# Fewer warm-up matmuls, and the first weight chunk loaded and rounded in two halves

### What is the reference?

```python
z_l, z_g, v = h @ W_lang.T, h @ W_grav.T, h @ W_V.T
zn  = z_l / norm(z_l)
A_l = relu(zn @ zn.T) * not_eye
A_g = exp(-dist2(z_g) / (2 * sigma**2)) * not_eye
K   = w * rows_to_one(A_l * adj) + (1 - w) * rows_to_one(A_g * adj)
x   = layernorm(x + (K @ v) @ W_O.T)
x   = layernorm(x + (adj * adj) @ x + bias)
```

### What was edited?

The eleven warm-up matmuls become eight. Chunk 0 of `lang` is loaded by two DMAs of 256 columns each, with a semaphore each, and VectorE rounds it in two instructions, the second of them behind the low part of the input chunk. TensorE takes the two output column groups of the first half (high-high, then high-low), and then those of the second half. The third pass, the other chunks and the arithmetic stay.

```diff
-WARM_UP = 11
+WARM_UP = 8
...
-        lang_loaded = [sem(f"lang_loaded{c}") for c in range(DC)]
+        lang_loaded_half = [sem(f"lang_loaded_half{h}") for h in range(2)]
+        lang_loaded = [None] + [sem(f"lang_loaded{c}") for c in range(1, DC)]
...
             sp.dma_start(hT_raw0[:, 0, :], xT[0, 0]).then_inc(hT0_loaded[0], 16)
-            sp.dma_start(lang_raw[:, 0, :], w_langT[0:PART, :]).then_inc(lang_loaded[0], 16)
+            half = DIM // 2
+            for h in range(2):
+                sp.dma_start(lang_raw[:, 0, h * half:(h + 1) * half], w_langT[0:PART, h * half:(h + 1) * half])\
+                    .then_inc(lang_loaded_half[h], 16)
             load_grav(0)
...
-                pe.wait_ge(lang_hi_ready, 1)
                 pe.wait_ge(split_hi, HT0_HI[0])
-                for j in range(DC):
-                    pe.matmul(fill_bank(j), lang_hi[:, 0, column(j)], hT_hi[0][:, 0, :], start=True, stop=False)
-                pe.wait_ge(split_lo, HT0_LO_FIRST)
-                for j in range(DC):
-                    pe.matmul(fill_bank(j), lang_hi[:, 0, column(j)], hT_lo[0][:, 0, :], start=False, stop=False)
+                for h in range(2):
+                    pe.wait_ge(lang_hi_ready, h + 1)
+                    for j in (2 * h, 2 * h + 1):
+                        pe.matmul(fill_bank(j), lang_hi[:, 0, column(j)], hT_hi[0][:, 0, :], start=True, stop=False)
+                    pe.wait_ge(split_lo, HT0_LO_FIRST)
+                    for j in (2 * h, 2 * h + 1):
+                        pe.matmul(fill_bank(j), lang_hi[:, 0, column(j)], hT_lo[0][:, 0, :], start=False, stop=False)
                 pe.wait_ge(split_lo, LANG_LO_FIRST)
...
-                    pe.wait_ge(lang_hi_ready, k + 1)
+                    pe.wait_ge(lang_hi_ready, k + 2)
...
+            def lang_high_part(h):
+
+                part = slice(h * DIM // 2, (h + 1) * DIM // 2)
+                dve.wait_ge(lang_loaded_half[h], 16)
+                dve.tensor_copy(lang_hi[:, 0, part], lang_raw[:, 0, part]).then_inc(lang_hi_ready, 1)
+
             def lang_low(c):
-                dve.wait_ge(lang_hi_ready, c + 1)
+                dve.wait_ge(lang_hi_ready, c + 2)
...
-            lang_high(0)
+            lang_high_part(0)
             split(hT_raw0, hT_hi[0], hT_lo[0], 0, HT0_HI[0])
+            lang_high_part(1)
             lang_low(0)
```

### What did one profiled run look like?

How to read it: one execution, slowest core, us unless ns; L and a number is a source line. 1 busy time by engine, 2 the same in 40 slices (tenths; PEclk the granted TensorE clock), 3 DMA queues, 4 the chain that set the end, 5 groups by cost and what they waited for, 6 DMA issues and landing times.

```text
span 121.2 us, 1784 instructions; the slowest of 8 cores (120.0 to 121.2 us)
## 1 busy us (share of the span) xinstructions
PE 114.5 (94%) x678; PEld 89.0 (73%) x678; DVE 50.0 (41%) x136; ACT 55.7 (46%) x112; POOL 33.2 (27%) x71
## 2 busy tenths in 40 slices
PE   6999999999999999999999999999999999999730
PEld 6978888888889888888888988888758468374100
DVE  0548930000001950000005995884067095197851
ACT  4232663754100586316111024794129848477670
POOL 1000075758000095004400030000024036063970
PEclk9999888888888888888888888888888888888886
DMA  4899999998600000000000000000000004004035
GB/s 101 192 291 326 311 318 307 279 293 201 264 0 5 0 0 0 0 0 3 5 0 0 5 3 0 0 0 0 0 0 0 5 0 151 24 0 173 0 135 211
DMA packets 5960, 10.92 MB, mean 90 GB/s; under 512 B 576, under 2 KB 704, under 8 KB 5952
## 3 DMA queue, kind: packets, MB, share of 16 engines
q1 hardware_dynamic: 5808, 10.55, 29.0%
q10 hardware_dynamic: 144, 0.26, 0.6%
HBM read 8.72 MB, written 2.10 MB: 89 GB/s over the span
## 4 chain that ended last, share of the span: by engine, by line
PE 91%; POOL 4%; DVE 1%; issue 1%; POOLq 1%
PE ring L316 7%; PE gram L294 7%; PE ring L276 7%; PE ring L278 7%; PE ring L277 7%; PE ring L318 7%; PE ring L317 7%; PE ring L385 4%; PE ring L325 4%; PE ring L258 4%; PE ring L260 3%; PE ring L259 3%; PE gram L277 3%; PE ring L377 3%; PE gram L276 3%; PE ring L378 3%
## 5 line engine op out<-in xcount | busy, mean ns | idle before, releaser
L316 PE MATMUL ring<-lang_hi,hT_hi 128*128 128x512 f32 x32 | 14.2, 444 | 0.0
L317 PE MATMUL ring<-lang_lo,hT_hi 128*128 128x512 f32 x32 | 13.9, 433 | 0.0
L318 PE MATMUL ring<-lang_hi,hT_lo 128*128 128x512 f32 x32 | 13.9, 433 | 0.0
L436 ACT ACTIVATE zT<-ring 128x512 f32<-128x512 f32 x12 | 6.7, 599 | 11.8 <-PE ring L278 9.4
L635 DVE TENSOR_TENSOR lang_lo<-ring,lang_hi 128x512 fp32r<-128x512 f32 x4 | 2.7, 682 | 21.8 <-ACT lang_hi L436 21.8
L780 DVE BATCH_NORM_STATS2 st<-ring 128x6 f32<-128x512 f32 x8 | 5.5, 690 | 13.0 <-PE ring L325 13.0
L660 DVE TENSOR_TENSOR D<-gram,small_in 128x256 f32<-128x256 f32 x4 | 1.6, 419 | 22.0 <-PE gram L294 22.0
L940 POOL TENSOR_TENSOR neg_m<-zero_eps,mv 128x1 f32<-128x1 f32 x11 | 2.6, 237 | 27.4 <-DVE mv L788 27.4
L316 PEld LDWEIGHTS ring<-lang_hi,hT_hi 128*128 128x128 f32 x32 | 7.0, 218 | 4.3 <-issue 2.0
L456 ACT ACTIVATE scale_cols<-scale_turned 32x128 f32<-32x128 f32 x16 | 4.9, 306 | 9.8 <-DVE scale_turned L669 9.5
L294 PEld LDWEIGHTS gram<-zT 128*64 128x64 f32 x256 | 8.7, 155 | 0.8 <-issue 0.8
(11 more groups left out here) (106 smaller groups left out, 261.0 us busy)
## 6 DMA issues: line engine op xcount, KB each, us to landing
stage<-xT SPq DMA_DIRECT2D x8, 256.0 KB, 8.1
stage<-x SPq DMA_DIRECT2D x2, 1024.0 KB, 10.0
out<-stage SPq DMA_DIRECT2D x7, 256.0 KB, 2.1
stage<-w_langT SPq DMA_DIRECT2D x4, 256.0 KB, 6.5
stage<-w_gravT SPq DMA_DIRECT2D x4, 256.0 KB, 7.8
stage<-w_v SPq DMA_DIRECT2D x4, 256.0 KB, 6.6
stage<-w_oT SPq DMA_DIRECT2D x4, 256.0 KB, 7.0
bias_b<-bias SPq DMA_DIRECT2D x1, 256.0 KB, 12.4
```

Source lines behind the costliest of these rows:

```text
L316: pe.matmul(fill_bank(n), hT_hi[b][:, c, sl], M_hi[:, c, :], start=c == 0, stop=False)
L317: pe.matmul(fill_bank(n), hT_hi[b][:, c, sl], M_lo[:, c, :], start=False, stop=False)
L318: last = pe.matmul(fill_bank(n), hT_lo[b][:, c, sl], M_hi[:, c, :], start=False, stop=c == DC - 1)
L436: act.activation(dst, fill_bank(n), ACT.Copy).then_inc(taken, 1)
```

### How long did it take before?

| what | before |
|---|---|
| time, median of 3 runs (lowest to highest) | 123.03 us (122.86 to 123.1) |
| the profiled execution: its time; span of its slowest core (core 1) | 123.0 us; 121.2 us |
| spans of cores 0 to 7 | 120.5, 121.2, 120.8, 121.1, 120.9, 120.4, 120.0, 120.6 us |
| TensorE busy on core 1 | 114.5 us (94%) |
| VectorE, ScalarE, GpSimd busy on core 1 | 50.0, 55.7, 33.2 us |
| share of TensorE in the chain that ended last | 91% |

### What was predicted before the run?

TensorE, busy 94% of the span, was taken to bound the kernel. A first product 1.29 us sooner, worth 0.73 us at the slow pitch, less 0.1 us for waits and a DMA issue, gave 122.4 us, range 122.0 to 123.1.

### What happened to the run time?

The changed kernel takes 122.28 us (median of 5 runs, the lowest 122.18), the kernel before 123.03 us beside it, 0.75 us more. The profiled execution took 122.18 us.

What follows compares the result with a forecast made beforehand.

Steps and rivals of the forecast that it cites:

- TensorE bounds the kernel, so a lead at the front arrives at the end: Whole kernel: TensorE is busy 94% of the span, so a microsecond its first real product moves should arrive at the end.
- Sixteen warm-up passes end near 4.42 us: Kernel start, core 1: at 0.215 us a pass, sixteen passes end near 4.42 us, 1.29 us sooner than twenty-two.
- The lead is made at the slow clock, so 1.29 us of it are worth 0.73, less 0.1 for waits: First products: 1.29 us hold about 3.2 slow products, later costing 0.23 us each: 0.73 us, less 0.1 us.
- the 0.1 us for waits: Front of the kernel: 0.1 us taken off for short waits on late weights and one more DMA issue before grav.
- The first half of the weights is ready at 4.47 us: Chunk 0 weights: rounding half takes about 0.22 us, so a half landing no sooner than the whole is ready at 4.47.
- The weights "must follow": Chunk 0 weights: with warm-ups ending near 4.42 us, the rounded weights, ready at 4.68 us on core 1, must come sooner.
- The strongest rival: Before the first product: a gap delays one core's clock rise, costing 1.2 us against 0.73; near 123.5 us; slower 0.13.

### Why was the prediction right?

**The main cause.** The last three warm-ups stood in the way of work whose data were there: on the slowest core the rounded inputs were ready at 4.38 us and the rounded weights at 4.68, and the first product came at 5.71, behind the warm-ups. With the warm-ups cut from eleven to eight and nothing else changed, the kernel took 0.9963 of the time before (0.9945 to 0.998); with the weights halved and eleven warm-ups kept, 0.9999 (0.9988 to 1.0011). Both together gave 0.9948 (0.9928 to 0.9968), with medians of 122.28 us against 123.03.

**TensorE bounds the kernel, so a lead at the front arrives at the end: right.** The slowest core starts the second part of the `grav` projection at 21.25 us before and at 20.41 after, 0.84 us sooner, and its span is 0.8 us shorter (121.2 and 120.4 us). With the warm-ups cut alone the two numbers are 20.34 and 120.3, with the halves alone 21.09 and 121.1. What is won by 21 us arrives at the end. The first weight load of that part, on core 1 before and after:

```profile
21.25 0.22 PEld L276 LDWEIGHTS gram<-hT_hi,grav_hi 128*128 128x128 f32 x1
...
20.41 0.22 PEld L280 LDWEIGHTS gram<-hT_hi,grav_hi 128*128 128x128 f32 x1
```

**Sixteen warm-up passes end near 4.42 us: right.** On the four cores where the data were there, the first product came at 4.43 us (its weight load at 4.36).

**The lead is made at the slow clock, so 1.29 us of it are worth 0.73, less 0.1 for waits: right in mechanism, its size in part by luck.** Core 4, on which the clock rose at about the same time in both traces, shows each step: 1.28 us of lead at the first product, 0.79 us after eight products, 0.66 us behind a wait of 0.16 us for the `grav` weights, and 0.7 us in the span. The forecast was 0.63 us; the measured ratio is worth 0.64, the medians differ by 0.75. On core 1, for which the sum was made, the steps came out otherwise: its weights landed late, its first product came only 0.35 us sooner (5.71 to 5.36), and its clock was up by 5.3 us where before it rose near 7, so that its first `grav` product still came 0.91 us sooner (8.95 to 8.04). That earlier rise was not forecast and is luck. So is the 0.1 us for waits: it fits core 4, but on six of the other seven cores TensorE waited for one half of the weights for 0.28 to 0.63 us. The size is borne out by the repeated times. The mean of the eight cores fits it (0.86 us of lead at the first product, 0.66 at the first `grav` product), though it holds an earlier rise as well: the first fast weight load came at 6.0 us in the mean before and at 5.4 after. That the change itself brings the rise forward is not borne out: with the halves and eleven warm-ups it came at 5.3 us in the mean, and the time was that of the kernel before.

**The first half of the weights is ready at 4.47 us: too early on several cores.** Rounding half a chunk took 0.29 us, not 0.22, and on three of eight cores it could only begin at 4.57 to 4.92 us, so that TensorE began at 4.97 to 5.33. What saved the term is that on these three cores the clock had, in this execution, already risen: two weight loads took 0.30 us there, and 0.47 to 0.55 on the other five, where it rose during them or later. The second half came late as well: on three other cores TensorE waited 0.28 to 0.50 us for it.

**The weights "must follow": not shown.** That the split was needed for the gain was an assumption. With the whole chunk and eight warm-ups the first product comes 0.11 us later in the mean (4.82 against 4.71 us), and the first `grav` product at the same time (7.84 and 7.83 us); the ratios 0.9963 and 0.9948 lie within each other's intervals. The difference of the two ratios, about 0.2 us, may belong to the halves; the runs don't settle it.

**The strongest rival, a gap between the last warm-up and the first product that delays the rise of the clock: it did not come, and the runs do not show that the gap is what matters.** After eight warm-ups three cores stood idle for 0.54 to 0.63 us ahead of their first product, and their clock was up when they went on. With five warm-ups all cores stood idle there, for 0.68 to 1.96 us, weight loads stayed slow up to about 11 us on the latest cores, where about 7 us had been the latest in the kernel before, and the first `grav` product came 1.61 us later in the mean (9.44 against 7.83 us), no sooner than without any warm-up (9.46). So a warm-up can end too early; whether the gap or the smaller number of warm-ups does it was not tried apart. The Trainium skill, page "TensorE: Matmul & The Clock Gate", Part 1 on the clock gate, has a picture that fits: the lower clock is the default, activity releases it, and the moment depends on when the kernel's first matmul happens to come. The traces agree that the moment is not fixed: in one and the same execution of the kernel before, cores that started together rose between 4.6 and 7.1 us. What sets it on a core they do not show.

**The later fall of the granted clock to 0.81 cost nothing extra.** After the change it came sooner, between 9.5 and 10.5 us on the eight cores instead of 10.4 to 11.5. It moved about as far as the work: from the first `grav` product to the second part of that projection the cores took 12.22 us in the mean, before and after.

### What carries over to other kernels?

Warm-up work on TensorE should not last beyond the moment when the data come: past it each microsecond costs the real work that would have fitted in, at the slow pitch (here 0.66 us for 1.28). It can also end too early: here five warm-ups, with TensorE idle for 0.7 to 2.0 us behind them, were worth no more than none. When a core's first work is bound by a filler, a faster load behind it is worth nothing by itself. Read such a change on cores on which the clock rose alike, or on many cores, since the moment of the rise alone moves a core by over a microsecond.

### What did the runs show of the hardware that was not expected?

Whether the granted clock falls to 0.81 went with how the kernel starts, and it is worth far more than the change studied. With eight or eleven warm-ups none of 49 executions kept the full clock on all eight cores (the fastest took 122.08 us); with five or none 5 of 13 did, and took 110.3 to 111.1 us. In part of the others some cores kept it, always two neighbours alike. The profiled execution with eight warm-ups and the whole chunk shows it:

```profile
core 4: 107.1 us, clock 0.996
core 5: 105.8 us, clock 0.990
core 6: 119.9 us, clock 0.825
core 7: 120.0 us, clock 0.820
```

The same section of the Trainium skill's page "TensorE: Matmul & The Clock Gate" tells of a current limit that takes a whole die to 13/16 of the clock once three of its cores run dense matmuls. The level agrees: stretches behind the fall show 0.81 (the 0.82 of these rows is a mean over the span, its start included). The rest does not: two cores of a die kept 0.99 beside two at 0.82, and with five warm-ups eight cores, TensorE busy for 97% of the time or more, were granted the full clock up to 100 us. What in the start decides it was not tried.

Two DMAs of 128 KB in place of one of 256 KB did not bring the first half measurably sooner: its rounding could begin at 4.34 us in the mean of the 32 cores of the four traces with halves, that of the whole chunk at 4.36 us in the mean of the 16 cores of the two traces without. What the half saves is rounding time, 0.29 us against 0.43. And the second half, issued half a microsecond behind the first, could on ten of the 32 cores be rounded only 1.4 to 2.0 us after it, since VectorE had to wait for its DMA.
